# Three residual buffers, the root ahead of the high halves, strip 7's raw rows later, and the large filter in the accumulator's buffer

### What does this kernel compute?

```python
F_att, F_idt = (x[:, :ATT], x[:, ATT:])                # ATT = 16
pooled = F_att.mean(axis=(2, 3))
h1 = jax.nn.gelu(pooled @ w1.T + b1, approximate=False)
k = (h1 @ w2.T + b2).reshape(B, ATT, SK, SK)           # a 3x3 filter per image and channel
...
out_lk = lax.conv_general_dilated(F_att, lk_filter, window_strides=(1, 1), padding=((lp, lp), (lp, lp)), dimension_numbers=('NCHW', 'OIHW', 'NCHW'))   # 13x13
out = jnp.concatenate([out_lk + out_dk, F_idt], axis=1)
out = jnp.einsum('bchw,oc->bohw', out, fusion_w) + fusion_b[None, :, None, None]
...
x = x + _L0_conv_ref(_gn(x), ...)
```

### What does the change do?

`rest` has three buffers; tile i + 3 is asked for when tile i is done, and three tiles are loaded at the start. The 13x13 filter that is read once for its largest magnitude no longer has a buffer of its own but lies in `y`, the accumulator, which is first written later. Raw rows of strip 7 (asked for in strip 4) are issued behind the first finished tile's residual load and stores and no longer ahead of them; those of strip 8 (asked for in strip 5) are issued at the strip's start and no longer behind the first tile. In strip 2 ScalarE computes the root of image 0 ahead of strip 3's high halves.

```diff
+RESTS = 3
...
-        rest = sb("rest", [128, 2, PIX])
+        rest = sb("rest", [128, RESTS, PIX])
         cst = sb("cst", [128, NCONST])
-        lk_all = sb("lk_all", [128, ATT * ATT * LK * LK // 128])
+        lk_all = y[:, :, :, :].rearrange("p q n e -> p (q n e)")[:, 0:ATT * ATT * LK * LK // 128]
...
-        rest_loaded = [sem(f"rest_loaded{k}") for k in range(2)]
+        rest_loaded = [sem(f"rest_loaded{k}") for k in range(RESTS)]
...
                 sp.wait_ge(out_ready, units_until(i))
-                if i + 2 < B * TILES:
-                    load_rest(i + 2)
+                if i + RESTS < B * TILES:
+                    load_rest(i + RESTS)
                 for part, k, ch in idt_parts + att_parts:
                     store_part(sp, i, part, k, ch)
...
             load_raw(sp, 4)
-            for i in range(2):
+            for i in range(RESTS):
                 load_rest(i)
...
-                if 1 < s < S - 3 and s != T - 1:
+                if 1 < s < S - 3 and s != T - 2:
                     load_raw(sp, s + 3)
...
                 for i in tiles:
                     store(i)
-                    if s == T - 1 and i == tiles[0]:
+                    if s == T - 2 and i == tiles[0]:
                         load_raw(sp, s + 3)
...
                         if s == 2:
+                            x_root_of(0)
                             split_high(3)
-                            x_root_of(0)
                             place(1, 0)
                             place(1, 1)
...
-                dve.wait_ge(rest_loaded[i % 2], 32 * (i // 2 + 1))
+                dve.wait_ge(rest_loaded[i % RESTS], 32 * (i // RESTS + 1))
                 nc.vector.scalar_tensor_tensor(out=xr[:, load_of(i) % R, cols], in0=fused(g), scalar=bias[:, image:image + 1],
-                                               in1=rest[:, i % 2, cols], op0=ALU.add, op1=ALU.add).then_inc(out_ready, 1)
+                                               in1=rest[:, i % RESTS, cols], op0=ALU.add, op1=ALU.add).then_inc(out_ready, 1)
```

More of the change, by code:

```diff
@@ L453, in load_rest @@
                 for part, k, ch in att_parts:
-                    sp.dma_start(rest[part, i % 2, :].rearrange("c (p n) -> c p n", p=TA),
-                                 x_v[image, k, ch, TA * tile:TA * tile + TA, :]).then_inc(rest_loaded[i % 2], 16)
+                    sp.dma_start(rest[part, i % RESTS, :].rearrange("c (p n) -> c p n", p=TA),
+                                 x_v[image, k, ch, TA * tile:TA * tile + TA, :]).then_inc(rest_loaded[i % RESTS], 16)
             def store(i):
                 sp.wait_ge(out_ready, units_until(i))
-                if i + 2 < B * TILES:
-                    load_rest(i + 2)
+                if i + RESTS < B * TILES:
+                    load_rest(i + RESTS)
                 for part, k, ch in idt_parts + att_parts:
@@ L631, in _ @@
             act.dma_start(cst[:, 0:MIX], consts[:, 0:MIX]).then_inc(const_loaded, 16)
-            act.dma_start(lk_all[:, :], lkflat).then_inc(lk_loaded, 16)
+            act.dma_start(lk_all, lkflat).then_inc(lk_loaded, 16)
             load_raw(act, 0, (0,))
@@ L1078, in _ @@
             dve.wait_ge(lk_loaded, 16)
-            link(nc.vector.tensor_reduce(mags[:, 0:1], lk_all[:, :], AX.X, ALU.max, apply_absolute_value=True))
+            link(nc.vector.tensor_reduce(mags[:, 0:1], lk_all, AX.X, ALU.max, apply_absolute_value=True))
             chunk_statistics(0, 2)
```

### Where does the old version spend its time?

How to read it: one execution, slowest core, us unless ns; L and a number is a source line. 1 busy time by engine, 2 the same in 40 slices (tenths; PEclk the granted TensorE clock), 3 DMA queues, 4 the chain that set the end, 5 groups by cost and what they waited for, 6 DMA issues and landing times.

```text
span 328.6 us, 6668 instructions; the slowest of 8 cores (324.3 to 328.6 us)
## 1 busy us (share of the span) xinstructions
PE 294.2 (90%) x2578; PEld 240.1 (73%) x2578; DVE 206.5 (63%) x410; ACT 193.8 (59%) x239; POOL 136.9 (42%) x87
## 2 busy tenths in 40 slices
PE   0136999999699999998999999999999999999992
PEld 0033555559687888986888988999888888888870
DVE  2889989999377376384388698332544543452472
ACT  1066857994797485952893885878854865050020
POOL 4031009855707417895509715555175174000000
PEclk9999999999899999999999999999999999999999
DMA  7999996795165894699599999793068553444456
GB/s 173 295 304 199 209 262 130 167 216 95 48 154 135 197 230 125 145 224 268 142 208 257 229 187 225 194 175 50 2 158 207 141 138 106 120 125 119 120 132 181
DMA packets 40816, 55.78 MB, mean 170 GB/s; under 512 B 4496, under 2 KB 38160, under 8 KB 40784
## 3 DMA queue, kind: packets, MB, share of 16 engines
q1 hardware_dynamic: 39536, 53.78, 70.6%
q10 hardware_dynamic: 1248, 1.57, 1.7%
HBM read 36.46 MB, written 18.87 MB: 168 GB/s over the span
## 4 chain that ended last, share of the span: by engine, by line
PE 62%; DVE 9%; ACT 7%; DMA 4%; issue 4%; POOL 3%; SPq 2%; ACTq 0%; DVEq 0%; POOLq 0%
PE conv L1282 44%; PE fus L1364 16%; DMA rest<-in_x 3%; DVE z_lo L1003 1%; ACT z_f L653 1%; DVE xr L1059 1%; DVE zx L998 1%; DMA out<-xr 1%; ACT xr L728 1%; DVE w_lo L937 1%; POOL wab L620 1%; POOL zd L545 1%; ACT z_hi L710 1%; SPq L348 1%; SPq L389 1%
## 5 line engine op out<-in xcount | busy, mean ns | idle before, releaser
L1282 PE MATMUL conv<-z_lo,w_hi 128*128 128x192 f16 (+1 forms) x660 | 163.7, 248 | 0.0
L1282 PE MATMUL conv<-z_hi,w_hi 128*128 128x192 f16 (+1 forms) x660 | 163.7, 248 | 0.0
L1282 PE MATMUL conv<-z_hi,w_lo 128*128 128x192 f16 (+1 forms) x660 | 163.7, 248 | 0.0
L728 ACT ACTIVATE xr<-y 32x384 f32<-32x384 f32 x92 | 50.7, 551 | 66.8 <-DVE y L1037 65.7
L1059 DVE SCALAR_TENSOR_TENSOR xr<-fus,bias,rest 128x384 f32<-128x384 f32 x94 | 56.9, 614 | 30.7 <-PE fus L1364 26.8
L1364 PE MATMUL fus<-xr,wx 128*128 128x384 f32 x188 | 72.4, 496 | 1.8 <-DVE xr L1059 1.6
L1282 PEld LDWEIGHTS conv<-z_lo,w_hi 128*128 128x128 f16 x660 | 64.7, 98 | 12.3 <-issue 12.1
L1282 PEld LDWEIGHTS conv<-z_hi,w_hi 128*128 128x128 f16 x660 | 65.2, 99 | 7.3
L1282 PEld LDWEIGHTS conv<-z_hi,w_lo 128*128 128x128 f16 x660 | 64.7, 98 | 0.1
L653 ACT ACTIVATE z_f<-z_f,shf,scl 64x2112 f32<-64x2112 f32 (+2 forms) x28 | 46.3, 1668 | 0.4
L878 DVE BATCH_NORM_STATS2 x_stats<-xr 96x6 f32<-96x512 f32 x72 | 44.1, 674 | 1.0 <-DMA xr<-in_x 0.8
(11 more groups left out here) (150 smaller groups left out, 308.2 us busy)
## 6 DMA issues: line engine op xcount, KB each, us to landing
xr<-in_x SPq DMA_DIRECT2D x60, 288.0 KB, 7.8
out<-xr SPq DMA_DIRECT2D x44, 288.0 KB, 3.6
rest<-in_x SPq DMA_DIRECT2D x48, 96.0 KB, 2.8
out<-xr SPq DMA_DIRECT2D x44, 96.0 KB, 3.7
z_f<-in_x SPq DMA_DIRECT2D x28, 132.0 KB, 8.7
xr<-in_x SPq DMA_DIRECT2D x6, 384.0 KB, 10.4
att_in<-in_x SPq DMA_DIRECT2D x6, 384.0 KB, 9.2
xr<-in_wbase SPq DMA_DIRECT2D x1, 1024.0 KB, 15.1
```

Of the source, the lines that this page charges most:

```text
L728: last = nc.scalar.activation(dst, src, ACT.Copy)
L1282: ins = nc.tensor.matmul(dst[:, :, n0:n1], w, z, start=(first and i == 0 and n == 0), stop=(last and i == len(some) - 1 and n == 2))
```

### What were the times without the change?

| | before |
|---|---|
| median of 3 runs | 330.09 us |
| the profiled execution's own time | 330.41 us |
| its span on the slowest core (6) | 328.6 us |
| spans of the 8 cores | 324.3 to 328.6 us |
| TensorE busy | 294.2 us (90%) |
| VectorE busy | 206.5 us (63%) |
| ScalarE busy | 193.8 us (59%) |
| GpSimd busy | 136.9 us (42%) |
| chain that ended last, on TensorE | 62% |
| residual load, two issues a tile, 96 KB each | 2.8 us to landing (median) |

### Faster or slower?

The kernel now needs 0.93% less time.

The changed kernel takes 327.95 us (median of 6 runs, 327.16 to 328.62) against 330.87 us of the kernel before beside it (6 runs, 329.59 to 332.8): ratio 0.9907, 95% interval 0.9881 to 0.9933, that is 3.1 us faster (2.2 to 3.9). The profiled execution took 327.16 us; its slowest core is again core 6, with a span of 325.3 us.

A forecast was written before the change was run, and what follows sets the result against it. The prediction took TensorE to set the time from about 60 to 312 us. Its terms, 1.7 + 1.3 = 3.0 us on core 6, were taken as 2.8 us: 330.09 - 2.8 = 327.3 us, likely range 325.7 to 329.2 us.

The forecast's parts named there:

- TensorE sets the time, so only its waits are to be won: From about 60 to 312 us TensorE is all but always busy; the change touches waits of 2.8 and 1.3 us on core 6.
- The shift's wait shrinks to about 0.9 us: Strip 2, core 6: TensorE's 2.8 us wait for image 0's identity channels shrinks, as the root starts 1.86 us earlier.
- The pipeline moves up by 1.7 us and not more: Strip 2, core 6: ScalarE's placing copies still end near 92.1 us, so the pipeline behind the swap gains about 1.7 us.
- I don't count the clock: Core 6, 90 to 92 us: the clock at 0.55 after the wait might be avoided; no time counted for it.
- The residual rows' wait returns 1.3 us: Near 153.40 us, core 6: earlier residual loads and later strip 7 raw rows return TensorE's 1.3 us wait for a fusion bank.
- Sum, cut to 2.8 us: 1.7 + 1.3 = 3.0 us on core 6, taken as 2.8 us since not all slow cores have the second wait.
- its first term: The 1.7 us in the sum, for the pipeline behind the root's swap in strip 2.
- The risk: Later high halves and extra early residual load delay GpSimd's low halves or image 1's statistics; TensorE waits: about 330.2 us.

### Why was the prediction right, and where its steps missed?

The prediction was 327.3 us, 2.8 us faster; measured were 327.95 us and 3.1 us (2.2 to 3.9). The main cause is that two separate waits of TensorE went: the one for a fusion bank that VectorE could not empty for want of residual rows, which was up to 1.9 us of a core's span and is worth 1.5 us of the kernel's time (with the root left in its old place and the rest of the change made, the ratio was 0.9954, 0.9926 to 0.9982), and the one for the shift of image 0's identity channels, 2.7 to 2.8 us on five of the eight cores, which is worth the rest, 1.6 us by difference. Taken alone the second is not shown to be a gain in the kernel's time: with only the root moved the kernel took 329.17 us against 330.25 us, ratio 0.9984 (0.9953 to 1.0014). It is one for the average core: the spans of all eight cores, averaged over all executions, fell by 1.15 us (0.8 to 1.5) with only the root moved, and by 0.7 us (0.5 to 1.0) with everything but the root.

Two pieces of a core's span are used below. The stretch of strip 2 runs from TensorE's first matmul on image 0's identity statistics (it gets there at 80.8 to 84.1 us, by the core) to its first on image 1's attention statistics. The next piece runs from there to image 1's identity statistics and holds the wait for residual rows.

*TensorE sets the time, so only its waits are to be won.* Right. Its busy time is 294.2 us before and after; the span fell by 3.3 us.

*The shift's wait shrinks to about 0.9 us because the root starts 1.86 us earlier.* The direction was right, the size was not: it went to nothing on every core. I had kept the 1.28 us table load between variance and root. In the changed kernel it runs during ScalarE's wait for the variance (at 82.11 us, the variance came at 85.88 us), and the root takes 0.2 us. The Trainium skill, "ScalarE: Activation LUTs", section "What ACT_TABLE_LOAD costs", gives 1283 ns for the load, which the trace agrees with (1.28 us), and 1380 ns more for a drain; no such time is seen here, the root began 0.01 us behind the load before the change (86.09 + 1.28 = 87.37, root at 87.38 us).

*The pipeline moves up by 1.7 us and not more, as ScalarE's placing copies still end near 92 us and VectorE can empty no bank before them.* Right as a limit: a new wait of 1.4 us stands there. With the placing copies put ahead of the high halves, strip 2 fell from 22.0 to 20.7 us, so those high halves are its cause. But 1.7 us was priced on core 6 alone, and cores differ. Its strip 2 went from 24.9 to 22.0 us, which is 2.9 us and not 1.7: 1.4 us less waiting and the time at the low clock. Strip 2 took 20.6 us (22.0 less the 1.4 us wait after the change), plus the wait, plus what the low clock cost: before the change 23.4 us with a 2.8 us wait at the full clock, 25.0 us and in other runs 26.5 us with the same wait and a spell at the low clock, and 21.2 to 21.5 us on the three cores where TensorE came to the first statistics matmul last, at 82.6 us or later, and waited 0.5 to 0.8 us. GpSimd's differences, from which the high halves are made, were done at 84.15 us on core 1 and at 83.88 us on core 6, so ScalarE made the halves at nearly the same time; but TensorE was 2.5 us later on core 1, and the variance with it (86.72 against 84.23 us). On such a late core the high halves had been made while ScalarE waited for the variance anyway. Before the change, core 1, ScalarE:

```profile
84.18 0.83 ACT L709 ACTIVATE z_hi<-zx 128x735 f16<-128x735 f32 x1 [1.25 <-POOL zd L545]
84.92 1.42 ACT L710 ACTIVATE z_hi<-zd 128x1470 f16<-128x1470 f32 x1
```

There the new order puts 2.2 us of them behind the variance and loses 0.5 to 0.8 us. So the swap takes 1.4 to 3.1 us from cores that are early (4.5 us from a stretch of 26.5 us, as other runs had it) and adds some to cores that are late. In the profiled execution with only the root moved the slowest core came to the matmul at 83.9 us, and it still had the residual rows' wait (next piece 118.2 us). That is the step that was mis-sized: I read the size from one core. That the total came near all the same is in part luck: the term was too small for the early cores and had the wrong sign for the late ones.

*I don't count the clock.* That was too careful. On early cores the clock was at 0.50 to 0.55 for one to three windows of 2 us, after the wait of 2.8 us, and that came to 1.6 or 3.1 us on top. The same wait in the same kernel, with only the order of the raw rows changed: the first of these windows is of core 6, the others are of core 5 (us, busy us of PE, PEld, DVE, ACT, POOL, PEclk, DMA share, GB/s):

```profile
90.00:92.00 2.00, 2.00 (x26) 2.00 (x25) 2.00 (x7) 1.95 (x4) 0.03 (x1) 1.00 0.00 0
...
90.00:92.00 2.00, 2.00 (x14) 1.85 (x15) 1.30 (x4) 1.94 (x5) 1.44 (x1) 0.50 0.00 0
92.00:94.00 2.00, 2.00 (x14) 1.86 (x13) 1.31 (x4) 1.95 (x4) 0.00 (x0) 0.50 0.32 46
94.00:96.00 2.00, 2.00 (x15) 1.85 (x13) 0.94 (x2) 1.96 (x4) 0.00 (x0) 0.51 0.85 264
```

Core 6 did 26 matmuls in the window from 90 us and strip 2 in 23.4 us, core 5 did 14 and took 26.5 us. The Trainium skill, "TensorE: Matmul & The Clock Gate", section "What's actually happening", has the same two levels, 1.2 and 2.4 GHz, and a watch that runs free of the kernel, so that the same program meets it differently from run to run; that the two cores differ agrees with it.

*The residual rows' wait returns 1.3 us, by the third buffer and the later raw rows.* Right in mechanism and nearly in size (1.5 us), and more than enough was done: with the raw rows' order alone the ratio is 0.9959, with three buffers alone 0.9957, and each takes TensorE's share of the wait away on all eight cores (the piece of the span that holds it is 116.2 to 116.3 us, before 116.2 to 118.1).

*Sum, cut to 2.8 us since not all slow cores have the second wait.* The sum held, though its first term was formed from a saving on the wait that was too small and a limit that was about right. The pieces of the eight cores of the trace before show how the parts combine: with strip 2 set to 22.0 us the slowest core would be core 1 at 327.3 us, with the middle set to 116.2 us core 0 at 327.5 us, with both core 1 at 326.1 us, against 328.6 us. These are 1.3, 1.1 and 2.5 us less; the measured ratios give 0.5, 1.5 and 3.1 us, each known to about 1 us. Both agree with two parts that simply add up, and neither proves it. Why the root alone gives the slowest core less than the average one isn't settled: it may be this or chance.

*The risk, that the later high halves or the third early load hold something up.* Not seen with the change as made: the next piece did not grow, and TensorE comes to the first statistics matmul at 82.2 us in the mean with three loads (root left in place) and 82.3 us with two. It is real, though, 4.5 us further on: with the high halves behind the placing copies as well, everything was given back (331.73 us against 328.47 us for the change). Strip 2 shrank to 20.7 us, but the next piece grew to 117.8 to 120.8 us, as the late low halves pushed GpSimd's differences onto VectorE's work, which took 3.3 us longer beside them on the slowest core.

### What carries over to other kernels?

Where one program runs on several cores and the slowest counts, cut each core's span at two or three events before pricing a wait: a change that shortens a stretch on early cores can do little while late cores set the time. Look at the mean span of all cores beside the slowest core's time: from the same executions it showed the root's place as a gain of 1.15 us (0.8 to 1.5), where the slowest core's ratio of 0.9984 left it open. Put a job that others wait for ahead of a job with slack, but look at what the second job was filling: here the high halves had used a wait, and they now stand behind it. When a load is late, look first at what is ahead of it in the queue; moving that was worth as much as another buffer.

### What did the runs show of the hardware?

Instructions of VectorE that read two operands from SBUF take longer beside GpSimd's subtractions. The kernel computes image 0's filter near 35 us, where GpSimd is idle, and image 1's near 128 us. In the changed kernel, core 6, near 35 us (start us, us, what):

```profile
34.67 0.22 DVE L926 TENSOR_TENSOR kprod<-cst,hid 128x72 f32<-128x72 f32 x1
...
35.39 0.76 DVE L933 TENSOR_TENSOR vprod<-taps,kern 128x576 f32<-128x576 f16 x1
```

The small addition between them took 0.17 us. With the placing copies ahead of the high halves, GpSimd's subtractions run beside the second image's chain. On core 1 `kprod` then took 1.58 us and ended at 130.52 us, GpSimd's subtraction beside it at 130.44 us; the addition took 1.20 us and ended at 132.02 us, within 0.1 us of the end of the first of the two `zd` subtractions (130.51 us and half of 3.18 us); `vprod` took 2.25 us on all eight cores and ended, on core 1, 0.62 us behind the second (133.69 us). The kernel before and the changed one have the same on a smaller scale: `kprod` takes 0.79 us at 127.58 us on core 6 after the change and ends 0.09 us behind GpSimd's last subtraction (128.28 us). So VectorE's two-operand instructions seem to have stood until GpSimd's was through. The reductions, with one operand, kept their 0.23 and 0.75 us. The Trainium skill, "SBUF — State Buffer", section "Who interferes with whom", calls the port pair that the two engines share an exclusive lock, and says that a VectorE instruction with two SBUF inputs contends with a GpSimd instruction that reads SBUF, that issue order decides which of them blocks, and that a reduction never contends on this chip; the trace agrees in which instructions were stretched and in where they ended.

The clock after one and the same wait of 2.7 to 2.8 us fell on some cores and not on others, which made strip 2 take 23.4, 25.0 or 26.5 us in cores that were otherwise alike. A wait of 2.4 us was followed by the low clock once too (0.71 and 0.50 in two windows of 2 us, core 1, with the placing copies ahead of the high halves).
